# Products with the values for two key steps at a time, a third buffer of exponentials, and unrolled loops, in a two-layer attention kernel

## The edit

`weigh` is no longer called once in each step: in every even step `s` from 2 on it is called for `s - 2` and `s - 1`, and what is left of a unit (two steps, or one where their number is odd) follows in step 0 of the next unit (`rest`). `E` has three buffers in all stages, taken in turn through the units, and the exponentials of a step wait for one `weigh` less. The loops over units are written out on TensorE, ScalarE, VectorE, GpSimd and in the DMA queue's program. The weights of the gates, used before the first attention, move into `E`'s space.

```diff
-                self.gate_w = sb("gate_weights", [P, KC, len(self.GATES), D])
+                at = nv + KC * 2 * P
+                self.gate_w = spare[:, at:at + KC * len(self.GATES) * D].rearrange("p (c k n) -> p c k n", c=KC, k=len(self.GATES))
...
-            PV0 = 2
+            PV0 = 4
...
-                NE = 2 + a.KT % 2
+                NE = 3
...
-                def ebuf(s):
-                    return 2 if s == a.KT - 1 and a.KT % 2 else s % 2
+                def ebuf(u, s):
+                    return (u * a.KT + s) % NE
...
-                            last = eng.matmul(ps[32 * h:32 * h + 32, 4, :], V[0:a.KW[s], s, h // 2, h % 2 * 32:h % 2 * 32 + 32], E[0:a.KW[s], ebuf(s), h, :],
+                            last = eng.matmul(ps[32 * h:32 * h + 32, 4, :], V[0:a.KW[s], s, h // 2, h % 2 * 32:h % 2 * 32 + 32], E[0:a.KW[s], ebuf(u, s), h, :],
                                               start=(s == 0), stop=(s == a.KT - 1))
                         last.then_inc(s_pv, 1)
+
+                    def rest(u):
+
+                        for s in range((a.KT - 1) // 2 * 2, a.KT):
+                            weigh(u, s, u * a.EV + 2 * s, u == 0)
...
                             scores(u, s, free, 1)
                             for v, k in beside[1:2]:
                                 search(v, k)
-                            if s > 0:
-                                weigh(u, s - 1, before, first)
-                            elif not first:
-                                weigh(u - 1, a.KT - 1, n - 2, False)
+                            if s > 0 and s % 2 == 0:
+                                weigh(u, s - 2, n - 4, first)
+                                weigh(u, s - 1, n - 2, first)
+                            elif s == 0 and not first:
+                                rest(u - 1)
                             for v, k in beside[2:]:
                                 search(v, k)
...
-                    with eng.Fori(1, a.U // 2 - 1) as i:
-                        unit(2 * i)
-                        unit(2 * i + 1)
+                    for u in range(2, a.U - 2):
+                        unit(u)
                     unit(a.U - 2, left=1)
                     unit(a.U - 1, left=0)
-                    weigh(a.U - 1, a.KT - 1, a.U * a.EV - 2, False)
+                    rest(a.U - 1)
...
-                                eng.wait_ge(s_pv, PV0 + u * a.KT + s - 1)
-                            eng.activation(E[0:a.KW[s], ebuf(s), 2 * p:2 * p + 2, :], ps[0:a.KW[s], 2 * p:2 * p + 2, :],
+                                eng.wait_ge(s_pv, PV0 + u * a.KT + s - 2)
+                            eng.activation(E[0:a.KW[s], ebuf(u, s), 2 * p:2 * p + 2, :], ps[0:a.KW[s], 2 * p:2 * p + 2, :],
...
-                    with eng.Fori(1, a.U // 2) as i:
-                        maxima(2 * i)
-                        maxima(2 * i + 1)
+                    for v in range(2, a.U):
+                        maxima(v)
```

More of the change, by code:

```diff
@@ L757, in _ @@
                     stage_pair(0)
-                    if a.J > G:
-                        with eng.Fori(1, a.J // 2 - 1) as i:
-                            stage_pair(i)
+                    for i in range(1, a.J // 2 - 1):
+                        stage_pair(i)
                     stage_pair(a.J // 2 - 1, last=True)
@@ L802, in stage_pair @@
                                     divide(eng, u, i, par, b, j + 1 + ahead)
-                    with eng.Fori(0, a.J // 2 - 1) as i:
+                    for i in range(a.J // 2 - 1):
                         stage_pair(i)
@@ L892, in unit @@
                                 flip(u + 1, u + 2, 0)
-                            before = n
                             n += 2
```

## The computation

```python
scores = jnp.einsum('bhqd,bhkd->bhqk', qh, kh) / jnp.sqrt(jnp.float32(DK))
w = jax.nn.softmax(scores, axis=-1)
ctx = jnp.einsum('bhqk,bhkd->bhqd', w, vh)
```

## Where the time went without the edit

| | before |
|---|---|
| time, median of 3 runs | 2925.91 us (2923.27 to 2932.8) |
| profiled execution, span | 2924.7 us |
| TensorE matmuls busy | 2681.2 us (92%), 13756 instructions |
| VectorE busy | 2086.8 us (71%) |
| ScalarE busy | 1625.5 us (56%) |
| GpSimd busy | 288.7 us (10%) |
| value products, L860 | 5760 |
| exponentials, L928 | 1440, two per key step |
| reductions of searches, L991 | 2880, busy 1784.4 us |

### Its profile

The page is one execution under the profiler, slowest core; times in us unless marked ns, Lnnn a source line. Parts: engine busy times, 40 slices in busy tenths (PEclk is TensorE's granted clock), DMA queues, the critical chain, the costliest instruction groups (busy, mean ns, idle before and its releaser), DMA issues. The chain is left out here.

```text
span 2924.7 us, 47776 instructions
## 1 busy us (share of the span) xinstructions
PE 2681.2 (92%) x13756; PEld 972.6 (33%) x13756; DVE 2086.8 (71%) x3901; ACT 1625.5 (56%) x1812; POOL 288.7 (10%) x240
## 2 busy tenths in 40 slices
PE   6699899799999699898999998899999889999989
PEld 3322222223223323232233265323222432222356
DVE  5688688688883588687788431688888678888531
ACT  2066566566666156566666722267667427676621
POOL 3200000000002300000000020300000310000110
PEclk9599999899999789999999999899999979999999
DMA  6700400400000810303000000622422142424100
GB/s 200 108 5 5 50 6 6 49 4 8 6 6 22 132 36 9 45 8 42 8 8 8 19 23 1 133 30 35 55 33 34 62 76 35 55 34 55 43 9 22
DMA packets 91596, 111.61 MB, mean 38 GB/s; under 512 B 29168, under 2 KB 62448, under 8 KB 91376
## 3 DMA queue, kind: packets, MB, share of 16 engines
q1 hardware_dynamic: 90272, 108.84, 21.2%
q10 hardware_dynamic: 1232, 1.57, 0.2%
HBM read 73.57 MB, written 27.10 MB: 34 GB/s over the span
## 5 line engine op out<-in xcount | busy, mean ns | idle before, releaser
L991 DVE TENSOR_REDUCE mxa<-ps 128x1 f32<-128x512 f32 (+1 forms) x2880 | 1784.4, 677 | 313.0 <-PE ps L685 309.4
L928 ACT ACTIVATE Ea<-ps 128x1024 f32<-128x1024 f32 (+1 forms) x1440 | 1399.6, 1021 | 683.5 <-PE ps L847 682.7
L685 PE MATMUL ps<-Ka,Qa 96*128 (+1 forms) x3072 | 1038.1, 385 | 154.6 <-DVE mxa L991 79.3
L847 PE MATMUL ps<-Qa,Ka 99*128 (+2 forms) x2880 | 864.7, 383 | 8.8 <-DMA Qa<-mrowa 4.0
L860 PE MATMUL ps<-Ea,Va 128*32 128x512 f32 (+1 forms) x5760 | 769.9, 607 | 2.2 <-ACT Ea L928 2.2
L685 PEld LDWEIGHTS ps<-Ka,Qa 96*128 (+1 forms) x3072 | 244.8, 99 | 946.6 <-DVE mxa L991 408.2
L847 PEld LDWEIGHTS ps<-Qa,Ka 99*128 (+2 forms) x2880 | 271.0, 99 | 412.3 <-issue 69.2
L724 POOL TENSOR_TENSOR hT<-hT,inverse 64x512 f32<-64x512 f32 (+1 forms) x64 | 81.3, 1270 | 1930.0 <-DMA inverse<-inversesa 1895.6
L860 PEld LDWEIGHTS ps<-Ea,Va 128*32 128x32 f32 (+1 forms) x5760 | 113.5, 108 | 296.9 <-issue 286.0
L936 ACT ACTIVATE mrowa<-ps 12x512 bf16<-12x512 f32 x64 | 37.6, 587 | 147.1 <-PE ps L830 139.6
L414 PE MATMUL ps<-hT,wf1d 128*128 128x512 f32 x256 | 114.9, 605 | 4.0 <-ACT hidd L469 3.8
(11 more groups left out here) (73 smaller groups left out, 999.0 us busy)
## 6 DMA issues: line engine op xcount, KB each, us to landing
q_partsa<-partsd SPq DMA_DIRECT2D x32, 384.0 KB, 2.7
Qa<-q_partsa SPq DMA_DIRECT2D x48, 256.0 KB, 14.0
Qa<-q_partsa SPq DMA_DIRECT2D x96, 128.0 KB, 5.9
Ka<-k_partsa SPq DMA_DIRECT2D x96, 128.0 KB, 6.5
k_partsa<-partsd SPq DMA_DIRECT2D x30, 384.0 KB, 2.7
hT<-O SPq DMA_DIRECT2D x128, 64.0 KB
inverse<-inversesa SPq DMA_DIRECT2D x64, 128.0 KB
Ka<-k_partsa SPq DMA_DIRECT2D x24, 256.0 KB, 17.5
```

Of the source, the lines that this page charges most:

```text
L685: last = eng.matmul(ps[:, bank(place(v, k)), i * a.KBW[kb]:(i + 1) * a.KBW[kb]], Q[0:KQ, ds(j % 2, 1), h, ds(b * BLK + qt * P, P)].rearran ...
L847: last = eng.matmul(ps[0:a.KW[s], h, :], K[0:KQ + KM, ds(j % 2, 1), h, s * P:s * P + a.KW[s]].rearrange("p a t -> p (a t)"), Q[0:KQ + KM, ...
L928: eng.activation(E[0:a.KW[s], ebuf(s), 2 * p:2 * p + 2, :], ps[0:a.KW[s], 2 * p:2 * p + 2, :], ACT.Exp, scale=SCALE).then_inc(s_ex, 1)
L991: eng.tensor_reduce(to, of, AX.X, ALU.max).then_inc(s_max, 1)
```

## Expected

TensorE sets the attention pace, with searches waiting for three PSUM banks: 360 pairs x 0.33 = +119 us, unrolling -13, short reductions a little off, about +100 on 2926. Predicted 3025 us, 8 in 10 between 2930 and 3065.

## Measured

The kernel now needs 2.3% more time.

The changed kernel takes 2995.75 us (median of 4 runs, 2995.3 to 2997.24) against 2926.48 us (median of four runs of the kernel before): the ratio is 1.0234, with a 95% interval of 1.0219 to 1.0248. It is 69 us slower.

What follows compares the result with a forecast made beforehand.

Steps and rivals of the forecast that it cites:

- The gain, 0.24 us a pair: Attention stages, TensorE: two steps together pay entering (0.09) and leaving (0.15) the value products once, 0.24 us less a pair.
- The stop of the sixth search, 0.57 us: Between two value blocks the sixth search needs the third's bank, starting at 2.51 us instead of 1.94; TensorE stops 0.57 us.
- the 0.28 us from the end of a reduction to the search that takes the bank: Searches' PSUM banks: a bank freed by VectorE's reduction is written 0.28 us later (403.26, against 402.36 + 0.62).
- The undisturbed start: Sixth search on TensorE with no bank wait: nine places of 0.22 us, put at 1.94 us.
- Loops written out, 13 us: Loops over units: unrolling takes away a loop turn of about 0.56 us, 24 times, for -13 us.
- The exponentials have slack.: ScalarE in the attention stages: exponentials take 1.94 of a step's 2.84 us, so they have slack.
- The strongest way to the other side, 2827 us: VectorE's lag is absorbed, the stop never comes, each pair keeps 0.24 us: 2926 - 86 - 13 = 2827 us; faster 0.15.

## Looking back

### Why the prediction held, and which of its steps were off

**The main cause.** Pairing makes TensorE stay away from the searches and the scores for 1.86 us at a stretch, while the PSUM banks that feed the other two engines are as few as before: three of the searches for VectorE and four of the scores for ScalarE. With the value products put back after every step, and everything else of the change kept, the kernel took 2906.18 us, so the pairing alone costs 89.6 us of 2995.75. In the steady part it shows as the sixth search of a pair waiting for its bank: a pair takes 5.85 us against 5.68 for two steps. VectorE could have done its eight reductions (4.88 us) in that time, but it has only three banks to draw on while the block runs, and is idle for 0.97 us of each pair.

**The gain, 0.24 us a pair from entering and leaving the value products once.** Right. With each reduction and each exponential beside the searches cut to half its width, so that neither kind of bank is waited for, a pair takes 5.43 us, 0.25 less than two steps.

**The stop of the sixth search, 0.57 us.** The sixth search of a pair was to wait for the bank of the third. Right in kind and place, too large in size: 0.40 us. The term that failed is the 0.28 us from the end of a reduction to the search that takes the bank. In a steady pair after the change it is 0.12 us. The 0.28 had been read where two units of the looped program meet:

```profile
403.25 0.10 PEld L685 LDWEIGHTS ps<-Ka,Qa 96*128 x1 [0.56 <-issue]
```

The weight load ahead of that search shows 0.56 us of "issue", time in which it waited for nothing that the profile shows. In the kernel with the loops written out and the value products after every step, the same search starts 0.13 us after the reduction (401.66 against 400.91 + 0.62), so the delay belonged to the looped program. The undisturbed start was also added up a little early: nine places of 0.22 us are 1.98 and not 1.94. So a pair lost 0.17 us, not 0.33. This is the main reason why 3025 us was predicted and 2996 measured.

**Loops written out, 13 us.** The kernel with the loops written out, the third buffer and no pairs is 22 us faster than the kernel before. The loop turns were counted, but also the units without a turn are shorter in it: 46.30 us in place of 46.83 in the first attention. How much of the 22 us the third buffer has is not shown.

**"The exponentials have slack."** This step failed. An average of 1.94 us in 2.84 is slack only while the scores come evenly. Where no search stands beside, in the last unit of each stage and at the end of the one before, the exponentials set the pace already, and the block starves ScalarE: the last unit of the first attention went from 32.81 to 38.83 us. With pairs kept only beside searches the kernel took 2971.36 us, so these stretches cost 24 us. The forecast put nothing on them, and this hid part of the oversized stop: the stop was about 57 us too large in all (an estimate, 0.17 us in each of some 337 pairs with searches), and these 24 us were missing. That the total came within 29 us is partly luck.

**The strongest way to the other side, 2827 us.** It supposed that the whole 0.24 us is kept once the searches cause no stop. With every reduction beside the scores cut to half its width the searches caused none, and the pair only fell to 5.68 us, because the scores then waited for the banks that the exponentials still read; the kernel took 2934.79 us. Only with reductions and exponentials both cut to half was it 2859.82. The way was closed twice.

The Trainium skill says in "TensorEngine Tiling (Array Packing)", section "PSUM Bottleneck", that tiling makes TensorE faster but not the emptying of PSUM, which may become the limit. The value products here are such tiles, 32 columns each. The banks that bind are those of the searches, which are not (96 rows by 128 columns); for them this case's trace shows the same limit: a bank is written in a place of 0.22 us and takes 0.61 us to empty.

The pairs at the ends of units lost more than the steady ones. In the first attention a unit lost 48.08 - 46.30 = 1.78 us by the pairing. Seven of its eight pairs lost about 0.17 us each; the pair at the unit's end, which holds ten searches instead of eight, took 7.25 us against 6.71 for the same two steps without pairing. In the third attention, with four pairs in a unit, the pair of six searches lost 0.44 us as well (5.68 against 5.24). Which wait makes each of these was not taken apart and is left open.

### What to carry to other kernels

Before small pieces of work are merged into one long block to save switching, count what the other engines can live on while the block runs: the number of buffers between them and the blocked engine times the time to empty one. Here three banks of 0.61 us do not last through 1.86 us and the restart, and the eight reductions that were spread evenly then come in a bunch whose sixth member waits. An engine that has slack on average still needs its input evenly, and once one such wait is removed, look for the next one before the saving is counted.

### What the runs showed of the hardware

A search or a score of 512 columns starts 0.219 us after the one before (410.90 to 412.43 for seven places), at a granted clock of 1.00 (2.4 GHz) in a steady window of the kernel before. The Trainium skill, "TensorE: Matmul & The Clock Gate", section "Back-to-back issue gap", gives 512/2.4 + 2.5 = 216 ns for an isolated gap and about 131 ns for a sustained stream of such matmuls with their weight loads; the measurement here, a stream with a weight load for each matmul, is within 2% of the first figure and far from the second, and for this kernel the measurement holds.

At 0.61 us a reduction, a freed bank is written 0.12 us after the reduction of it ends, in the steady pair after the change (431.88 against 431.76). Eight value products hold TensorE for 1.00 us in a step and sixteen in one block for 1.86 us, so one block in place of two saves 0.14 us behind it; entering one takes 0.31 us from the search before it (433.19 to 433.50) in place of 0.22. Of waits, a total can mislead: the waits view of the kernel with value products after every step charges 676.6 us to reductions ahead of the searches' weight loads, though in a steady step the first search starts 1.00 us behind the block (412.14 against 411.14), and just so in the kernel before at a search to which no reduction is charged (408.06 against 407.06):

```profile
PEld ps L686 <- DVE mxa L993: 676.6, 907, 15.6
```

The time that pairing lost showed in the starts on TensorE's own line, as at the sixth search.
